# Attention outputs divided after packing: sums gathered by DMA, one wide reciprocal per call, spread by matmul

### What does this kernel compute?

```python
# each attention, before its output projection
attn = jax.nn.softmax(scores, axis=-1)                 # exp(s - max) / sum
o = jnp.einsum('bhqk,bkhd->bqhd', attn, v).reshape(B, L, C)
x = x + gate * (o @ w_o + b_o)                         # the cross attentions of the first two blocks have no gate
```

### What was edited?

ScalarE now copies the undivided output of each pair from PSUM to `onorm`, in the order of its own work, and issues two DMAs that gather the rows of sums (two rows of 512 each) into `sums`, 128x512, whose rows are set to 1.0 once before (and again before "w2"). SyncE packs the undivided rows as before. In the stage `post`, VectorE takes one reciprocal of all of `sums`; PE spreads the reciprocals to the 16 channels of each head with matmuls by a 0/1 matrix (`spread`, made by GpSimd at the start), and VectorE multiplies `ht` by the result in PSUM, ahead of the output projection. The transposes and the small reciprocal and multiply per pair are gone.

```diff
--- before.py
+++ after.py
@@ -264,7 +264,8 @@
         hid32 = onorm[:].rearrange("p (r n) -> p r n", r=2)
         st = area[:, 0:2048].bitcast(F16).rearrange("p (r s n) -> p r s n", r=2, s=2)
         pr = area[:, 0:RP * L].rearrange("p (r n) -> p r n", r=RP)
-        turned = area[:, 7168:8192]
+        sums = area[:, 7680:8192]
+        spread = router_s[:].rearrange("p b n -> p (b n)")[:, 0:P]
         hid = area[:, :].bitcast(F16).rearrange("p (r s k n) -> p r s k n", r=2, s=2, k=8)
         cx = area[0:S, 4096:4608].rearrange("p (b c) -> p b c", b=B)
         cxn = area[0:S, 4608:5632].rearrange("p (v b c) -> p v b c", v=2, b=B)
@@ -389,6 +390,15 @@
                     else:
                         dst = ks[:].rearrange("p (a two) n -> p a two n", two=2)[lo:lo + D, 4 * m:4 * m + 4, par, 0:n]
                     eng.dma_start(dst, src).then_inc(sem(name), mark(name, a, b, by=16))
+
+        def update_left(a, b):
+
+            if b:
+                return (a, b - 1, 1)
+            i = calls.index((a, b))
+            if not i:
+                return None
+            return ("m1", B - 1, 1) if a == "w2" else (*calls[i - 1], 1)
 
         def call_before(a, b):
             i = calls.index((a, b))
@@ -749,8 +759,16 @@
 
                 wo = att_views(a)[2]
                 pe.wait_ge(sem("ld_" + a), at("ld_" + a, "all"))
-                for g in range(2):
-                    pe.wait_ge(sem(f"pack{g}"), at(f"pack{g}", a, b, HP - 2 + g))
+                pe.wait_ge(sem("spread"), at("spread", 3))
+                pe.wait_ge(sem("inverse"), at("inverse", a, b))
+                for c in range(CC):
+                    k = open_slot(pe, ("inv", a, b, c))
+                    for qh in range(2):
+                        lo = 64 * qh + 32 * c
+                        mm = pe.matmul(sl[k][:, qh * 512:(qh + 1) * 512], spread[lo:lo + 8, :], sums[lo:lo + 8, :], start=True, stop=True)
+                    mm.then_inc(sem(f"full{k}"), 1)
+                for c in range(CC):
+                    emptied(pe, ("inv", a, b, c))
                 for g in range(2):
                     k = open_slot(pe, ("post", a, b, g))
                     for t in range(4):
@@ -1021,6 +1039,46 @@
                     act.wait_ge(sem("topd"), at("topd", a, b, n // 2, n % 2))
                     act.activation(top_p[n % 4], top_p[n % 4], ACT.Exp, scale=SCALE).then_inc(sem("tope"), mark("tope", a, b, n // 2, n % 2))
 
+                def out_copy(p):
+
+                    act.wait_ge(sem("pv"), at("pv", a, b, (p + 1) * per - 1))
+                    gn = group_no[(a, b, p)]
+                    if p == 0 and update_left(a, b):
+                        act.wait_ge(sem("xu"), at("xu", *update_left(a, b)))
+                    if gn > 1:
+                        before = next(k for k, v in group_no.items() if v == gn - 2)
+                        act.wait_ge(sem(f"pack{p % 2}"), at(f"pack{p % 2}", *before))
+                        act.wait_ge(sem(f"sums{p % 2}"), at(f"sums{p % 2}", *before))
+                    act.activation(onorm[:, (p % 2) * 512:(p % 2) * 512 + 512], sl[2 + 2 * (p % 2)][:, 0:512], ACT.Identity
+                                   ).then_inc(free(("o", a, b, p)), 1)
+
+                def sums_out(p):
+
+                    emptied(act, ("o", a, b, p))
+                    if p == 0 and (a, b) in (("x0", 0), ("w2", 0)):
+                        act.wait_ge(sem("sumset"), at("sumset", a))
+                    if p == 0 and call_before(a, b):
+                        filled(act, ("inv", *call_before(a, b), 1))
+                        filled(act, ("post", *update_left(a, b)))
+                    for qh in range(2):
+                        row, lo = 64 * qh + 32 * (p // 4) + 2 * (p % 4), (p % 2) * 512
+                        act.dma_start(sums[row:row + 2, :], onorm[64 * qh + D:64 * qh + 64:32, lo:lo + 512]
+                                      ).then_inc(sem(f"sums{p % 2}"), mark(f"sums{p % 2}", a, b, p, by=16))
+
+                def copies(i):
+
+                    if per == 2 and i >= 4:
+                        out_copy(i // 2 - 2) if i % 2 == 0 else sums_out(i // 2 - 2)
+                    elif per > 2 and i >= per and i % per in (2, 3):
+                        out_copy(i // per - 1) if i % per == 2 else sums_out(i // per - 1)
+
+                def last_copies():
+
+                    for p in (HP - 2, HP - 1) if per == 2 else (HP - 1,):
+                        out_copy(p)
+                        sums_out(p)
+
+                per = len(steps_of(kind)) // HP
                 if kind == "top":
                     top_side(start)
                 for i in range(len(steps_of(kind))):
@@ -1039,6 +1097,8 @@
                             top_exp(2 * HP - 1)
                     else:
                         act.activation(pr[0:nk, n % RP, :], src[0:nk, :], ACT.Exp, scale=SCALE).then_inc(free(("s", a, b, i)), 1)
+                    copies(i)
+                last_copies()
 
             def mlp(m, b, lowering):
                 if lowering:
@@ -1049,7 +1109,7 @@
                         filled(act, ("post", m, b - 1, r))
                     elif r == 0 and calls_before_mlp(m):
                         dve_done = calls_before_mlp(m)
-                        act.wait_ge(sem("on"), at("on", *dve_done, HP - 1))
+                        emptied(act, ("inv", *dve_done, 1))
                     for j in range(4 if m == "m1" else 8):
                         src = filled(act, ("up", m, b, r, j))
                         for n in range(2 if m == "m1" else 1):
@@ -1374,43 +1434,25 @@
                         else:
                             maxima(t[1], t[2]) if t[0] == "p1" else turned_out(t[1])
 
-                def normalize(p, part):
-
-
-                    gn = group_no[(a, b, p)]
-                    tv = turned[:, (p % 2) * 512:(p % 2) * 512 + 512]
-                    if part:
-                        if gn > 1:
-                            pb = group_key(gn - 2)
-                            dve.wait_ge(sem(f"pack{p % 2}"), at(f"pack{p % 2}", *pb))
-                        dve.transpose(onorm[:, (p % 2) * 512:(p % 2) * 512 + 512], tv).then_inc(sem("on"), mark("on", a, b, p))
-                        return
-                    dve.wait_ge(sem("pv"), at("pv", a, b, (p + 1) * per - 1))
-                    if gn > 1:
-                        dve.wait_ge(sem("on"), gn - 1)
-                    dve.transpose(tv, sl[2 + 2 * (p % 2)][:, 0:512]).then_inc(free(("o", a, b, p)), 1)
-                    emptied(dve, ("o", a, b, p))
-                    tq = tv.rearrange("p (q d) -> p q d", d=32)
-                    linked(dve.reciprocal(rec[:, 0:16], tq[:, :, D]))
-                    linked(dve.tensor_tensor(tq[:, :, 0:D], tq[:, :, 0:D], rec[:, 0:16].unsqueeze(2).to_broadcast([P, 16, D]), ALU.mult))
-
                 side(start)
                 if norms_ahead:
                     ln(*norms_ahead.pop())
-                steps = steps_of(kind)
-                per = len(steps) // HP
-                for i, (p, qh, kt) in enumerate(steps):
-                    side(ahead[i])
-                    if per == 2 and i >= 4:
-                        normalize(p - 2, i % 2)
-                    elif per > 2 and p and i % per in (2, 3):
-                        normalize(p - 1, i % per - 2)
-                for q in (HP - 2, HP - 1) if per == 2 else (HP - 1,):
-                    for part in range(2):
-                        normalize(q, part)
-
-            def group_key(n):
-                return next(k for k, v in group_no.items() if v == n)
+                for tasks in ahead:
+                    side(tasks)
+
+            def divide(a, b):
+
+                for g in range(2):
+                    dve.wait_ge(sem(f"sums{g}"), at(f"sums{g}", a, b, HP - 2 + g))
+                dve.reciprocal(sums, sums).then_inc(sem("inverse"), mark("inverse", a, b))
+                cuts = ((0, SHIFT, L - SHIFT), (L - SHIFT, 0, SHIFT)) if ATT[a]["kind"] == "win" else ((0, 0, L),)
+                for g in range(2):
+                    dve.wait_ge(sem(f"pack{g}"), at(f"pack{g}", a, b, HP - 2 + g))
+                for c in range(CC):
+                    src = filled(dve, ("inv", a, b, c))
+                    for lo, to, n in cuts:
+                        mm = dve.tensor_tensor(ht[:, b, c, to:to + n], src[:, lo:lo + n], ht[:, b, c, to:to + n], ALU.mult)
+                    mm.then_inc(free(("inv", a, b, c)), 1)
 
             added = []
             norms_ahead = []
@@ -1435,6 +1477,7 @@
                     dve.tensor_tensor(xs, tmp, xs, ALU.add).then_inc(sem("xu"), mark("xu", s, b, r))
 
             def post(a, b):
+                divide(a, b)
                 for g in range(2):
                     update(a, b, g, ATT[a]["gate"])
 
@@ -1622,6 +1665,14 @@
                 pool.memset(kv[ROWM:ROWM + 1, :, 0, :], 1.0)
                 pool.memset(kv[64 + ROWM:64 + ROWM + 1, :, 1, :], 1.0).then_inc(sem("kzero"), mark("kzero", 1))
```

(16 more changed lines are left out.)

### What does the profiler show before the change?

How to read it: one execution, slowest core, us unless ns; L and a number is a source line. 1 busy time by engine, 2 the same in 40 slices (tenths; PEclk the granted TensorE clock), 3 DMA queues, 4 the chain that set the end, 5 groups by cost and what they waited for, 6 DMA issues and landing times. The chain is left out here.

```text
span 1858.4 us, 25370 instructions
## 1 busy us (share of the span) xinstructions
PE 1341.5 (72%) x9073; PEld 699.1 (38%) x9073; DVE 1253.6 (67%) x3124; ACT 679.0 (37%) x820; POOL 526.3 (28%) x388
## 2 busy tenths in 40 slices
PE   2676867777677786778876664545447998999996
PEld 2432611112311113325554443323324556655565
DVE  8567388884788856675537466996997875434443
ACT  0243125666156673244423241331332211334431
POOL 6344025001030003332306452763762700000000
PEclk9765769999789997658996766556557999799998
DMA  5422601000500003311043613003003200000000
GB/s 174 117 59 53 138 10 55 7 7 9 114 4 7 7 7 84 83 34 31 1 91 80 137 31 74 1 9 71 1 10 111 80 1 12 1 1 12 12 13 12
DMA packets 57854, 81.71 MB, mean 44 GB/s; under 512 B 18557, under 2 KB 29058, under 8 KB 57474
## 3 DMA queue, kind: packets, MB, share of 16 engines
q1 hardware_dynamic: 43906, 55.09, 11.6%
q10 hardware_dynamic: 10272, 13.47, 4.1%
q0 software_dynamic: 3552, 11.54, 2.1%
HBM read 52.05 MB, written 17.25 MB: 37 GB/s over the span
## 5 line engine op out<-in xcount | busy, mean ns | idle before, releaser
L1041 ACT ACTIVATE area<-psum 128x1024 f32<-128x1024 f32 (+1 forms) x352 | 346.0, 1028 | 371.8 <-PE psum L707 312.9
L1324 DVE TENSOR_REDUCE mhalves<-psum 128x2 f16<-128x1024 f32 x256 | 307.0, 1224 | 37.9 <-PE psum L653 32.2
L734 PE MATMUL psum<-area,vs 128*32 128x512 f32 (+1 forms) x1408 | 232.2, 740 | 9.9 <-ACT area L1041 5.3
L707 PE MATMUL psum<-qs,ks 49*128 49x512 f16 (+1 forms) x640 | 139.4, 447 | 67.2 <-DVE mhalves L1324 25.5
L1660 POOL TENSOR_SCALAR vare<-mv 128x8 f32<-128x8 f32 x16 | 4.0, 248 | 588.5 <-DVE mv L1277 524.9
L653 PE MATMUL psum<-ks,qs 49*128 49x512 f16 x512 | 108.4, 423 | 74.1 <-ACT area L1041 49.6
L518 PE MATMUL psum<-ht,wm 128*128 128x512 f16 x576 | 133.4, 394 | 14.3 <-ACT area L1065 8.4
L695 PE MATMUL psum<-identf,vs 128*77 128x128 f32 x256 | 63.7, 428 | 99.1 <-POOL vs L1724 99.1
L707 PEld LDWEIGHTS psum<-qs,ks 49*128 49x128 f16 (+1 forms) x640 | 32.0, 104 | 260.6 <-issue 117.2
L1696 POOL MEMSET qs<- 1x4096 uint32 x10 | 35.0, 3504 | 329.0 <-PE psum L707 312.2
L1326 DVE TENSOR_REDUCE m<-psum 128x8 f16<-128x616 f32 (+1 forms) x96 | 88.2, 934 | 47.7 <-PE psum L661 46.9
(11 more groups left out here) (207 smaller groups left out, 2428.9 us busy)
## 6 DMA issues: line engine op xcount, KB each, us to landing
scratch<-area SPq DMA_DIRECT2D x28, 512.0 KB, 5.3
ht<-onorm SPq DMA_DIRECT2D x288, 32.0 KB, 2.0
qs<-scratch SPq DMA_DIRECT2D x60, 128.0 KB, 4.1
qs<-scratch ACTq DMA_DIRECT2D x60, 128.0 KB, 4.4
ks<-scratch SPq DMA_DIRECT2D x24, 128.0 KB, 4.0
ks<-scratch ACTq DMA_DIRECT2D x24, 128.0 KB, 6.7
stage<-in_L_xcond_w_m_dram POOLq DMA_DIRECT2D x12, 256.0 KB, 3.4
stage<-in_L_xcond_e_w_dram POOLq DMA_DIRECT2D x12, 256.0 KB, 3.1
```

Of the source, the lines that this page charges most:

```text
L707: mm = pe.matmul(sl[k][0:nk, j * 512:(j + 1) * 512], ks[lo:lo + HALF, 2 * p + j, at_:at_ + nk], qs[lo:lo + HALF, p, qh * 512:(qh + 1) * 51 ...
L734: mm = pe.matmul(o[32 * c:32 * c + 32, :], vs[0:nk, vt, 2 * p + j, :], e[qh][0:nk, j, :], start=(kt == 0), stop=(kind != "self" or kt == T ...
L1041: act.activation(pr[0:nk, n % RP, :], src[0:nk, :], ACT.Exp, scale=SCALE).then_inc(free(("s", a, b, i)), 1)
L1324: dve.tensor_reduce(mhalves[:, p % 2, n, :, t:t + 1], src, AX.X, ALU.max, negate=True).then_inc(free(("p1", a, b, p, u)), 1)
```

### How long did it take before?

| | |
|---|---|
| time, median of 3 runs | 1858.04 us (1855.57 to 1864.97) |
| the profiled execution | 1860.17 us, span 1858.4 us |
| PE busy | 1341.5 us (72%) |
| VectorE (DVE) busy | 1253.6 us (67%) |
| ScalarE (ACT) busy | 679.0 us (37%) |
| GpSimd (POOL) busy | 526.3 us (28%) |
| two transposes, reciprocal, multiply on VectorE, 80 of each | 56.5 + 55.5 + 20.3 + 53.8 = 186.1 us |
| packing DMAs, issue to landing | 2.0 us median, 352 issues on SyncE |

### What was predicted before the run?

The bound differs by stage: VectorE in top-16 attention, VectorE taking turns with PE and ScalarE in self attention. Terms -34 - 24 + 0 + 65 = +7 us gave a forecast of 1865 us, range 1832 to 1892.

### Did it help?

The kernel now needs 5.5% more time.

The changed kernel took 1963.05 us (median of 4 runs, 1955.02 to 1974.63) against 1858.55 us before: ratio 1.0547, 95% interval 1.0515 to 1.0578. It is slower by 5.5%, 104.5 us by the medians, where +7 us was forecast. The profiled span grew from 1858.4 to 1961.1 us.

What follows compares the result with a forecast made beforehand.

Steps and rivals of the forecast that it cites:

- 65 us on ten boundaries: After every attention call: a serial chain of reciprocal, spreading matmuls and multiplies ahead of the output projection, +65 us over ten calls.
- 58 us of savings in the attentions: VectorE loses 2.34 us per head pair: -34 us in top-16 attention, -24 us in cross and window calls, 0 in self.
- the reciprocal was estimated at 3.3 us: At each boundary: the reciprocal of 128x512, estimated at 3.3 us from 0.253 us for 16 columns.
- spreading plus multiplies at 4.5 us: At each boundary: two spreading matmul pairs and two 128x1024 multiplies of 1.23 us, about 4.5 us with the overlap.
- a part of its 7 us hidden: At the boundary shown, next scores come at 151.6, some 7 us behind 144.3; over ten calls, with a little hidden, +65.
- its old 7.07 us: Output projection at the end of the boundary chain, counted at 7.07 us long, as in the kernel before.
- Top-16 attention, -34 us forecast: Top-16 attention: VectorE, busy 218.5 of 240 us, is the bound, so nearly all its relief returns: -34 us.
- Cross and window calls, -24 us forecast: Four cross and two window calls: only 4 us a call counted, because SyncE issues stay: -24 us.
- SyncE's issue of those DMAs: Cross and window calls also pay for 4 to 6 SyncE issues a pair, which the change leaves in place.
- Self attention, 0 forecast: Self attention: VectorE's relief only partly time; ScalarE gains a copy and two DMA issues per pair: 0 us.
- The way named in which it might end faster: Wide reciprocal streams in about 0.7 us, boundary 4 us, cross calls return 8 us: about 1816 us; faster by over 0.5%: 0.30.

### Why was the prediction wrong?

**The main cause of the measured outcome.** The change made the kernel 5.5% slower (1858.55 to 1963.05 us) because it turned a division that ran beside PE's work, pair by pair, into a serial chain at each of ten call boundaries: a reciprocal of 3.34 us, spreading matmuls, two multiplies, and only then the output projection, which before had run under the splits. The boundaries grew by 121.4 us in all and the attentions gave back 19.9. With the whole division left out of the changed kernel it took 1845.25 us, with the reciprocal alone left out 1929.25; so the chain is worth 118 us of time, 34 of them the reciprocal. Part of the 118 is TensorE's clock: with PE kept busy in the chain's two waits by needless matmuls the changed kernel took 1943.8 us, 19 less.

**That the chain would cost: right. Its size: about half of what it was.** The forecast was 1865 us, +7: it put 65 us on ten boundaries, 6.5 each, against 58 us of savings in the attentions. The boundaries cost 12.1 each; this is the larger part of the miss, 56 us. The new links were priced close to what they took: the reciprocal was estimated at 3.3 us and took 3.34, and spreading plus multiplies at 4.5 us took 4.9 (141.53 to 146.46 us in the trace). For the reciprocal that was partly luck: the one row named for it, 0.253 us for 16 columns, gives 8.1 us for 512 by the number of columns alone, and the forecast does not say what it took off as a fixed part. What failed is this:
- The forecast took one boundary, between two cross calls, for all ten, and then called a part of its 7 us hidden. That one cost 10.85 us: the last split ended 1.5 us later than in the kernel before, the links took 0.5 us more than their estimates and the projection 1.6 us more. In the three into self or window calls with keys and values projected there, it was 15 to 18. At one of them PE stood idle for 10.23 us until the reciprocal, which VectorE reached only after four splits and two additions to `vs`. Before, the projection lay under exactly that work, and the first pass waited only 0.52 us on its DMA, so there was almost no slack to hide in. The changed kernel's timeline there, PE:

```profile
508.67 2.09 PE L768 MATMUL psum<-area,router_s 8*128 8x512 f32 x8 [10.23 <-DVE area L1447]
513.34 9.59 PE L528 MATMUL psum<-wa,ht 128*128 128x256 f32 x32 [2.58 <-issue]
522.86 0.82 PE L663 MATMUL psum<-ks,qs 49*128 49x512 f16 x6
```

  and the kernel before, where the projection was the last part of one unbroken run of matmuls:

```profile
469.57 12.47 PE L518 MATMUL psum<-wa,ht 128*128 128x256 f16 x80
482.56 0.39 PE L653 MATMUL psum<-ks,qs 49*128 49x512 f16 x2 [0.52 <-DMA ks<-scratch]
```

- The forecast kept the projection at its old 7.07 us. It took 8.72 us at the first boundary and 9.59 at the one above, for the same 32 matmuls, because the granted clock of its stretch was 0.81 and 0.74 instead of 1.00: it now followed an idle PE. Over the ten boundaries the projection took 91.7 us instead of 74.2. With extra matmuls in the waits the clock was 1.00 again, the projection took 7.1 us, and the kernel 1943.8 us, 19 us less than without. The kernel before held the sign of it already: ahead of the two MLPs its projection stood behind a wait of PE too, and took 8.54 and 8.57 us, at a clock of 0.83 (PE's timeline at both, and the window of the first):

```profile
837.97 8.54 PE L518 MATMUL psum<-wa,ht 128*128 128x256 f32 x32 [5.40 <-issue]
...
1414.76 8.57 PE L518 MATMUL psum<-wa,ht 128*128 128x256 f32 x32 [3.68 <-DMA ht<-onorm]
```

```profile
837.90:846.60 8.70, 8.63 (x34) 7.24 (x35) 1.33 (x3) 0.00 (x0) 0.00 (x0) 0.83 0.00 0
```

  The Trainium skill ("TensorE: Matmul & The Clock Gate", section "HAM oscillation — how this bites in real kernels") tells of bursts that each start at the lower clock because the engine waited between them. By that, the trace agrees: 1.00 behind other matmuls, 0.73 to 0.83 behind a wait, in both kernels.
- ScalarE's part, a copy and two DMA issues per pair ahead of the turned activations, was left out of the chain. It is small: with the division left out of the changed kernel and this part kept, the ten boundaries took 7.3 us more than in the kernel before.

**The savings: -58 us forecast, -20 us measured.** This is the smaller part of the miss, 38 us, and a failed step of its own: the -58 was to balance the +65.
- Top-16 attention, -34 us forecast, -10.5 measured. VectorE's busy share of 218.5 in 240 us was read as a sign that nearly all it does there is on the path. But the last four of a call's eight pairs were divided after the last unit of selection, when VectorE had nothing else to do and waited itself. The kernel before, VectorE's timeline, end of the last such call:

```profile
1392.43 1.22 DVE L1353 MAX8 ks<-ks 128x8 f32<-128x77 f32 x8
...
1403.03 0.71 DVE L1386 STREAM_TRANSPOSE onorm<-area 128x512 f32<-128x512 f32 x1 [0.49 <-DMA ht<-onorm]
1405.94 0.72 DVE L1391 STREAM_TRANSPOSE area<-psum 128x512 f32<-128x512 f32 x1 [2.19 <-PE psum L734]
```

  The selection units of that call did shrink, from 97.2 us between the first and the last MAX8 group's start to 89.4: 7.8 us for the four pairs that had stood between them. A later start took 3 of them back: the first MAX8 came 10.9 us behind the first pass instead of 7.8, as VectorE ended its update of x 2.6 us behind the start of the first pass (1389.90 against 1387.32), where it had ended 0.5 us ahead of it.
- Cross and window calls, -24 us forecast, -2.7 measured (-6.3 and +3.6). ScalarE's copy waited for the packing DMAs in VectorE's stead: 41.4 us of idle before the 80 copies, where VectorE had waited 32.3 us for them. SyncE's issue of those DMAs, which the forecast had named, is untouched by the change. Why the window calls became longer is not shown.
- Self attention, 0 forecast, -6.7 measured: right that VectorE's share there was hardly time.
- That this is not peculiar to the new route, the kernel before with a plain copy on VectorE in place of its four operations shows: 124 us of its work gone, nothing added, and only 22.6 us of time. Its two top-16 attentions gave back 11.5 us, its four cross ones 8.2, its two self ones 2.9, and the window ones took 2.4 more, so even without ScalarE's copies the forecast's -58 was not to be had.

**The way named in which it might end faster** needed the wide reciprocal to stream in about 0.7 us. It took 3.34. The Trainium skill ("VectorE: DVE Perf Modes", section "First, the fixed hardware budget") says that VectorE runs the reciprocal as an iterative divide with a repeat count of 8. The trace agrees in that it is slow per column: 3343 ns for 512 columns against 253 ns for 16 is 6.2 ns a column, and a multiply of 1024 columns took 1220 ns, 1.2 ns a column. So one reciprocal of 128x512 cost more than thirteen of 128x16.

### What carries over to other kernels?

Work that is spread along a stage beside a busy engine can cost almost nothing; gathered into one step between two stages it costs its full length, and whatever was hidden behind it comes out as well. Before moving work to a boundary, look at every kind of boundary in the trace, find what fills it and how much real waiting it holds, and read each engine's order there. A busy share near 90% over a stretch doesn't price the work that lies at its ends: look at when the moved operations ran, and what the engine waited for next to them. Look also for a place where the same work stands behind a wait already: the two boundaries ahead of the MLPs had the projection's price at the lower clock, 8.5 us, before anything was changed. If the gathered form is wanted, start it ahead of the other work of its engine: the reciprocal's place alone was worth 32 us here.

### What did the runs show of the hardware that I had not expected?

PE's own idle time was paid twice. In the changed kernel PE waits 6.1 to 10.2 us for the reciprocal, and 2.5 to 2.7 us for the multiplies right ahead of the projection. The spreading matmuls between the two waits ran at a granted clock of 0.50 (1.2 GHz) and took 2.09 us at the first boundary, where they took 1.14 us at 1.00 with PE kept busy in the wait. The projection's clock went from 1.00 (2.4 GHz throughout) down to 0.73 to 0.82, a mix of the two levels, and its 32 matmuls from 7.07 us to between 8.7 and 9.8. Eighteen needless matmuls per call, 180 in the run, kept PE busy in these waits and made the changed kernel 19 us faster (ratio to the kernel before 1.0441 against 1.0547).
